# Expert slots regrouped by quarters, each quarter combined over its own range of tokens

### What is the reference?

```python
flat_e = topk_idx.reshape(-1)                     # 8 experts of each of 2048 tokens
onehot = jax.nn.one_hot(flat_e, E)                # E = 64
prior = jnp.cumsum(onehot, axis=0) - onehot
pos = jnp.take_along_axis(prior, flat_e[:, None], axis=1)[:, 0]
valid = pos < CAP                                 # CAP = 64
dispatch = zeros((E, CAP, h)).at[flat_e, min(pos, CAP-1)].add(tokens[tidx] * valid)
g = einsum('ech,ehi->eci', dispatch, gate_w)      # h = 128, i = 64
u = einsum('ech,ehi->eci', dispatch, up_w)
expert_out = einsum('eci,eih->ech', silu(g) * u, down_w)
contrib = expert_out[flat_e, pos_c] * (topk_w * valid)
output = zeros((t, h)).at[tidx].add(contrib)      # + a shared expert
x = x + 0.5 * output
```

### What was edited?

Each expert's 64 slots are cut into four quarters of 16. A block of 128 slots is now one quarter of the eight experts of a group, in place of two whole experts, and the one-hot of quarter q covers a range of tokens, `WINDOWS[q]`. The slots are brought back to the order of experts for gate and up (in the copy to `xgT`) and taken out of it again in the copy to `hT`; the down projection writes 32 partitions at a time. A slot whose token lies outside its quarter's range is marked in `far_token`, and the loop for the rest covers all 16 tiles, four at a time, up to the last marked token.

```diff
+WINDOWS = ((0, 320), (64, 512), (144, 640), (224, 768))
+    QS = CAP // 4
+    WIDTH = [hi - lo for lo, hi in WINDOWS]
+    W_AT = [sum(WIDTH[:q]) for q in range(5)]
...
-        near_onehot = bufA[:, 2 * 4 * P:2 * 4 * P + 4 * FT].bitcast(bf16).rearrange("p (k q t) -> p k q t", k=2, t=FT)
+        near_onehot = bufA[:, 8 * P:24 * P].bitcast(bf16).rearrange("p (k t) -> p k t", k=2)
...
-        slot_tile = sb("slot_tile", [P, CH, EC, CAP], bf16)
+        slot_tile = sb("slot_tile", [P, CH, 4, EC, QS], bf16)
...
                 def down(c):
...
-                    for k in range(4):
-                        last = mm(bank[6 + c % 2][:, k * C:(k + 1) * C], hT[:, c % 2, k * P:(k + 1) * P],
-                                  w_down[:, 4 * c + k, :], start=True, stop=True)
+                    for q in range(4):
+                        for k in range(4):
+                            at = k * P + q * 2 * QS
+                            last = mm(bank[6 + c % 2][k * 2 * QS:(k + 1) * 2 * QS, q * C:(q + 1) * C],
+                                      hT[:, c % 2, at:at + 2 * QS], w_down[:, 4 * c + k, :], start=True, stop=True)
...
                 def near_combine(c):
...
                     for b, cols in ((0, slice(0, NEAR)), (1, slice(NEAR, FT))):
-                        for q in range(4):
+                        covering = [q for q in range(4) if WINDOWS[q][0] < cols.stop and WINDOWS[q][1] > cols.start]
+                        for q in covering:
+                            t0, t1 = max(WINDOWS[q][0], cols.start), min(WINDOWS[q][1], cols.stop)
+                            at = W_AT[q] + t0 - WINDOWS[q][0]
                             for part in range(3):
-                                last = mm(bank[NEAR_BANK[b]][:, 0:cols.stop - cols.start], yw[:, 4 * c + q, part, :],
-                                          near_onehot[:, c % 2, q, cols],
+                                last = mm(bank[NEAR_BANK[b]][:, t0 - cols.start:t1 - cols.start],
+                                          yw[:, 4 * c + q, part, :], near_onehot[:, c % 2, at:at + t1 - t0],
...
-                with pe.Fori(FAST // 2, TILES // 2) as it:
-                    with pe.If(it * (2 * P) <= last_tile):
-                        for u in range(2):
-                            pe.wait_ge(s_foh[n], it * 2 + (u + 1))
+                with pe.Fori(0, TILES // 4) as it:
+                    with pe.If(it * (4 * P) < last_tile):
+                        for u in range(4):
+                            pe.wait_ge(s_foh[n], it * 4 + (u + 1))
                             for j in range(PAIRS):
                                 last = mm(bank[6][:, 0:3 * C], far_onehot[:, j, :], yw[:, j, :, :],
                                           start=(j == 0), stop=(j == PAIRS - 1))
...
-                    nc.scalar.copy(xgT[:, c % 2, :], bank[0][:, :]).then_inc(s_xgT, 1)
+                    nc.scalar.copy(xgT[:, c % 2, :].rearrange("p (e q s) -> p q e s", e=EC, q=4),
+                                   bank[0][:, :].rearrange("p (q e s) -> p q e s", q=4, e=EC)).then_inc(s_xgT, 1)
...
-                        nc.scalar.copy(hT[:, k % 2, :], bank[4][:, :]).then_inc(s_hT, 1)
+                        for e2 in range(2):
+                            last = nc.scalar.copy(hT[:, k % 2, :].rearrange("p (j q e s) -> p j q e s", j=4, q=4, e=2)[:, :, :, e2, :],
+                                                  bank[4][:, :].rearrange("p (j e q s) -> p j q e s", j=4, e=2, q=4)[:, :, :, e2, :])
+                        last.then_inc(s_hT, 1)
...
-                    last = vec.tensor_scalar(near_onehot[:, k % 2, q, :], iota_near.rearrange("p i t -> p (i t)"),
+                    last = vec.tensor_scalar(near_onehot[:, k % 2, W_AT[q]:W_AT[q + 1]],
+                                             iota_near.rearrange("p i t -> p (i t)")[:, WINDOWS[q][0]:WINDOWS[q][1]],
                                              token[:, j:j + 1], None, ALU.is_equal)
...
-                        for e2 in range(2):
-                            q = slice(e2 * CAP, (e2 + 1) * CAP)
-                            o = C + e2 + 4 * c * (ROW + 2)
-                            w = bufB[q, o:o + 3 * (ROW + 2) + 1:ROW + 2]
-                            last = vec.tensor_tensor(wslot[q, 4 * c:4 * c + 4], w, picked[q, 4 * c:4 * c + 4, 2], ALU.mult)
-                        last.then_inc(s_wsl, 1)
+                        j = slice(4 * c, 4 * c + 4)
+                        step(vec.tensor_tensor(wown[:, :, :], rows[:, j, C + EC * c:C + EC * (c + 1)],
+                                               own_f.unsqueeze(1).to_broadcast([P, 4, EC]), ALU.mult))
+                        step(vec.tensor_reduce(wslot[:, j], wown[:, :, :], AX, ALU.add))
+                        vec.tensor_tensor(wslot[:, j], wslot[:, j], picked[:, j, 2], ALU.mult).then_inc(s_wsl, 1)
...
-                        vec.tensor_reduce(far[:, :], picked[:, :, 1], AX, ALU.max).then_inc(s_fart, 1)
+                        # in_window, below, far_token: five operations on 128 x 32
+                        vec.tensor_reduce(far[:, :], far_token[:, :], AX, ALU.max).then_inc(s_fart, 1)
```

More of the change, by code:

```diff
@@ L53, in macaron_block @@
         tri_f, before_f, own_f = piece(P), piece(P), piece(EC)
-        tile_start, ones_col, slot_half = piece(1), piece(1), piece(1)
+        tile_start, ones_col = piece(1), piece(1)
+        slot_half, window_lo, window_hi = piece(4), piece(4), piece(4)
         iota = piece(P)
@@ L89, in macaron_block @@
         xgT = bufA[:, 0:2 * 4 * P].rearrange("p (k s) -> p k s", k=2)
-        near_onehot = bufA[:, 2 * 4 * P:2 * 4 * P + 4 * FT].bitcast(bf16).rearrange("p (k q t) -> p k q t", k=2, t=FT)
+        near_onehot = bufA[:, 8 * P:24 * P].bitcast(bf16).rearrange("p (k t) -> p k t", k=2)
+        assert W_AT[4] <= 16 * P
         rows = bufB[:, :].rearrange("p (j c) -> p j c", c=ROW)
@@ L122, in macaron_block @@
         wslot = sb("wslot", [P, PAIRS])
+        wown = sb("wown", [P, 4, EC])
+        in_window = sb("in_window", [P, CH, 4])
+        below = sb("below", [P, CH, 4])
+        far_token = sb("far_token", [P, PAIRS])
         hs = sb("hs", [P, 2, 512])
@@ L500, in ffn @@
                         pe.wait_ge(s_cmp, CH * n + c - 1)
-                    pairs = [slot_tile[:, c, 2 * q:2 * q + 2, :].rearrange("p e s -> p (e s)") for q in range(4)]
+                    pairs = [slot_tile[:, c, q, :, :].rearrange("p e s -> p (e s)") for q in range(4)]
                     for q in range(4):
@@ L570, in near_combine @@
                     for b, cols in ((0, slice(0, NEAR)), (1, slice(NEAR, FT))):
-                        for q in range(4):
+                        covering = [q for q in range(4) if WINDOWS[q][0] < cols.stop and WINDOWS[q][1] > cols.start]
+                        for q in covering:
+                            t0, t1 = max(WINDOWS[q][0], cols.start), min(WINDOWS[q][1], cols.stop)
+                            at = W_AT[q] + t0 - WINDOWS[q][0]
                             for part in range(3):
-                                last = mm(bank[NEAR_BANK[b]][:, 0:cols.stop - cols.start], yw[:, 4 * c + q, part, :],
-                                          near_onehot[:, c % 2, q, cols],
-                                          start=(c == 0 and q == 0 and part == 0),
-                                          stop=(c == CH - 1 and q == 3 and part == 2))
+                                last = mm(bank[NEAR_BANK[b]][:, t0 - cols.start:t1 - cols.start],
+                                          yw[:, 4 * c + q, part, :], near_onehot[:, c % 2, at:at + t1 - t0],
+                                          start=(c == 0 and q == covering[0] and part == 0),
+                                          stop=(c == CH - 1 and q == covering[-1] and part == 2),
+                                          skip_group_check=True)
                         if c == CH - 1:
@@ L1026, in one_hot_tiles @@
                 def one_hot_tiles(c):
-                    vec.tensor_tensor(slot_tile[:, c, :, :],
-                                      is_from[:, c, :].unsqueeze(1).to_broadcast([P, EC, CAP]),
-                                      own[:, :].unsqueeze(2).to_broadcast([P, EC, CAP]), ALU.mult).then_inc(s_slt, 1)
+                    vec.tensor_tensor(slot_tile[:, c, :, :, :],
+                                      is_from[:, c, :].rearrange("p (q s) -> p q s", q=4).unsqueeze(2).to_broadcast([P, 4, EC, QS]),
+                                      own[:, :].unsqueeze(1).unsqueeze(3).to_broadcast([P, 4, EC, QS]),
+                                      ALU.mult).then_inc(s_slt, 1)
                 one_hot_tiles(0)
@@ L1040, in slots @@
                         vec.scalar_tensor_tensor(out=room[:, q], in0=got[:, :, 0], scalar=-1.0,
-                                                 in1=slot_half.to_broadcast([P, 4]), op0=ALU.mult, op1=ALU.add)\
+                                                 in1=slot_half, op0=ALU.mult, op1=ALU.add)\
```

(39 more changed lines are left out.)

### What did one profiled run look like?

How to read it: one execution, slowest core, us unless ns; L and a number is a source line. 1 busy time by engine, 2 the same in 40 slices (tenths; PEclk the granted TensorE clock), 3 DMA queues, 4 the chain that set the end, 5 groups by cost and what they waited for, 6 DMA issues and landing times.

```text
span 532.3 us, 11203 instructions
## 1 busy us (share of the span) xinstructions
PE 444.7 (84%) x3248; PEld 309.9 (58%) x3248; DVE 332.2 (62%) x1424; ACT 316.1 (59%) x999; POOL 199.0 (37%) x250
## 2 busy tenths in 40 slices
PE   0935799985699999999999999999999565579996
PEld 0734667652356666666676766666675445367763
DVE  4778576654666565565665656556566387676663
ACT  1547433321278778787787877877888462833331
POOL 2004774003064372643644536336232000677300
PEclk9965699995589999999999999999999895579998
DMA  8951322000111111111101010110100021122102
GB/s 266 411 154 40 82 75 53 1 1 1 25 36 41 31 31 31 30 39 26 35 24 40 20 41 20 39 40 20 40 22 20 2 80 40 48 79 75 39 1 80
DMA packets 24066, 29.04 MB, mean 55 GB/s; under 512 B 7888, under 2 KB 18256, under 8 KB 23760
## 3 DMA queue, kind: packets, MB, share of 16 engines
q1 hardware_dynamic: 20800, 21.41, 14.1%
q0 software_dynamic: 3072, 6.30, 4.5%
q10 hardware_dynamic: 144, 0.76, 0.4%
HBM read 15.87 MB, written 4.19 MB: 38 GB/s over the span
## 4 chain that ended last, share of the span: by engine, by line
PE 67%; DVE 12%; ACT 6%; issue 6%; POOL 5%; DMA 3%; DVEq 0%; ACTq 0%; SPq 0%; POOLq 0%
PE bank L573 12%; PE bank L686 9%; PE bank L664 8%; PE bank L655 5%; PE bank L637 5%; PE bank L652 5%; PE bank L698 5%; POOL bufB L348 5%; PE bank L622 4%; PE bank L673 4%; DVE bufB L1232 3%; PE bank L560 2%; PE bank L536 2%; PE bank L472 2%; DVE xn L966 2%
## 5 line engine op out<-in xcount | busy, mean ns | idle before, releaser
L348 POOL DMA_INDIRECT bufB<-gather_table,token_u x64 | 65.1, 1017 | 95.4 <-DVE token_u L1052 76.8
L871 ACT COPY bufB<-bank 128x384 f32<-128x384 f32 x128 | 61.4, 479 | 46.4 <-PE bank L664 36.3
L1232 DVE TENSOR_TENSOR bufB<-bank,bufB 128x256 f32<-128x256 f32 x64 | 27.2, 424 | 91.7 <-PE bank L655 81.8
L382 POOL TENSOR_TENSOR inv_wide<-rinv,const 128x256 f32<-128x256 f32 x64 | 48.9, 765 | 79.0 <-DVE rinv L1223 77.9
L664 PE MATMUL bank<-const,bufC 128*128 128x128 f32 x384 | 68.7, 288 | 0.0
L373 POOL TENSOR_TENSOR bufA<-bufA,const 128x512 f32<-128x512 f32 x32 | 43.4, 1358 | 59.2 <-DMA bufA<-bufA 59.2
L573 PE MATMUL bank<-bufA,bufB 128*128 128x512 bf16 (+1 forms) x384 | 64.7, 326 | 0.0
L864 ACT ACTIVATE bufC<-bufB,nmax 128x256 f32<-128x256 f32 x128 | 63.9, 499 | 0.0
L664 PEld LDWEIGHTS bank<-const,bufC 128*128 128x128 f32 x384 | 41.8, 141 | 34.8 <-issue 28.2
L862 ACT ACTIVATE bufC<-bufB,nmax 128x128 f32<-128x128 f32 x128 | 52.1, 407 | 11.7 <-DVE nmax L1242 11.2
L1242 DVE CUSTOM_DVE_ANT_0 bufB<-bank,const 128x256 f32<-128x256 f32 x128 | 53.6, 419 | 0.0
(11 more groups left out here) (138 smaller groups left out, 906.7 us busy)
## 6 DMA issues: line engine op xcount, KB each, us to landing
bufA<-bufA SPq DMA_DIRECT2D x128, 64.0 KB, 2.0
w_gu<-gate_up_dram SPq DMA_DIRECT2D x1, 4096.0 KB, 12.7
w_down<-down_dram SPq DMA_DIRECT2D x1, 2048.0 KB, 17.6
gather_table<-xn SPq DMA_DIRECT2D x2, 1024.0 KB, 10.9
x<-x_dram SPq DMA_DIRECT2D x4, 256.0 KB, 6.4
gather_table<-wdense SPq DMA_DIRECT2D x2, 512.0 KB, 4.2
bufB<-gather_table,token_u POOLq DMA_INDIRECT x64, 2.7
const<-shape_constants_dram ACTq DMA_DIRECT2D x1, 741.5 KB, 5.1
```

The costliest lines, as they stand in the source:

```text
L348: nc.gpsimd.indirect_dma_start(out=rows[:, j, :], out_offset=None, in_=table, in_offset=bass.IndirectOffsetOnAxis(ap=token_u[:, j:j + 1], ...
L871: nc.scalar.copy(pT[:, h % 4, :], bank[4 + h % 2][:, 0:3 * P]).then_inc(s_pt, 1)
```

### How long did it take before?

| what | value |
|---|---|
| time, median of 3 runs | 536.96 us (534.38 to 537.87) |
| profiled execution, its own time | 534.21 us |
| its span in the profile | 532.3 us |
| TensorE matmul (PE) busy | 444.7 us (84%) |
| VectorE (DVE) busy | 332.2 us (62%) |
| ScalarE (ACT) busy | 316.1 us (59%) |
| GpSimd (POOL) busy | 199.0 us (37%) |
| share of L573 (the combine) in the chain that ended last | 12% |

### Did it help?

Change in run time: -3.0%.

| what | before | after |
|---|---|---|
| time, median | 535.67 us (4 runs) | 519.39 us (4 runs, 518.85 to 520.86) |
| ratio to before, 95% interval | 1 | 0.9698 (0.9651 to 0.9745) |
| span of the profiled execution | 532.3 us | 517.4 us |
| first expert stage: first gather to the last transposes (L603, now L621) | 45.72 to 116.68: 70.96 us | 45.69 to 106.55: 60.86 us |
| second expert stage, the same | 455.59 to 526.35: 70.76 us | 449.20 to 511.00: 61.80 us |

The time fell by 16.3 us (3.0%) and lies inside the range. The expert stages became shorter by 10.1 and 9.0 us, the attention between them, which the change does not touch, longer by 3.7, and what follows the last transposes longer by 0.45 (5.95 to 6.4): 14.9 us of span. The own times of the two profiled executions differ by 14.7 us (534.21 to 519.51), a little less than the medians.

The account below looks back on a forecast made before the run. TensorE was taken to set the pace in the second half of each expert stage. Combine 24 us less, down 6 and stage ends 2 given back: 16 us off, so 521 us, range 510 to 534.

Parts of the forecast that it names:

- 24 us less combine: TensorE's combine, both expert stages: one-hot columns 3072 to 1808, 3.90 us to about 2.4; 16 x 1.5 = 24 us removed.
- 6 us more down: Down projection as 16 products of 32 columns: 1.6 us, taken between 1.09 and 2.04; +0.5 on six groups a stage.
- 2 us more waiting at the ends of the stages: End of each expert stage: last combine waits for its split; 1.1 us lost per stage, 2 us in all.
- The combine is on the path in all eight groups of a stage: Both expert stages: TensorE sets the pace, so all eight combines count, the last two back to back.
- the faster side: Gathers in the expert stages: 4.96 us a group, below a group's some 5.95 us, so they take nothing back.
- The wait that was named: Last combine of a stage: its split takes 3.5 us, the combine before covers only 2.4; 1.1 us lost.
- the slack: VectorE and ScalarE: the split copy to hT, added slot-weight operations and narrower one-hots fit in their slack.
- The attention between: Attention between the two expert stages: the prediction gave no term for any change in its time.
- A slot outside its range: Loop for the rest: one such slot costs four whole tiles, 43 us in one stage, 564 us; slower by over 1%: 0.16.

### Why was the prediction right in the sum, and which of its terms were not?

The forecast was 521 us, as 24 us less combine, 6 us more down and 2 us more waiting at the ends of the stages. Measured were 519.39 us against 535.67. The main cause is the one that was named: **the combine on TensorE multiplies 1808 one-hot columns for a group of slots in place of 3072, and takes 2.31 us in place of 3.90.** Sixteen combines make 25.5 us. With the regrouping kept and all ranges set back to 768 tokens, the kernel took 538.35 us, so the ranges bring 19 us and the regrouping by itself none. With TensorE's ranges kept and only VectorE's one-hots made over all 768 tokens again, it took 519.07 us, so nothing measurable of it comes from VectorE.

- **The combine is on the path in all eight groups of a stage: right until the end of the stage.** A group went from 6.95 to 5.36 us, by what the combine lost, and TensorE stayed without a break in the steady part. The gathers, four in 5.0 us, remained the faster side, as forecast. In the kernel after, the chain holds the first five combines and the last; behind the sixth and the seventh TensorE stood 0.3 and 1.2 us, so part of what these two lost came back as waiting, which is counted below with the ends.
- **Down would take 1.6 us a group and give 6 us back: wrong, nothing was given back.** This is the step that failed most, and the term of the sum that was mis-sized: 6 us put, about nothing measured. It was sized halfway between full overlap of the column groups (1.09 us) and a fixed 64 ns for each of 32 records (2.04 us). Measured were 1.01 us, or 32 ns a record; with the transposes next to it the pair went from 1.53 to 1.60 us. The floor was read off gate and up, where two column groups alternate, and was no floor. With the 16 products issued so that four in a row fall on the same 32 columns, down took 2.39 us and the kernel 537.19: the sixteen products cost nothing more because neighbours in the order fall on different column groups and overlap. The Trainium skill ("TensorE: Matmul & The Clock Gate", Part 3, Measured speedup vs the span model) gives a speedup of 2.38 times for three products of 32 columns on different column groups. The trace agrees in kind: with four groups the two orders here differ by 2.4 times (2.39 to 1.01), and three were not run.
- **The ends of the stages would cost 2 us in all: too little, they cost 4.3, and the starts 2.1 more.** The wait that was named came as put: the split of the last group took 3.5 us (100.39 to 103.85) and the last combine waited 1.2 us for it. But from the last transposes of hidden values to those of the stage's result the stage saved 2.65 us (13.25 to 10.60) where three shorter combines would give 4.8: 2.15 lost in each stage where 1.1 was put. The rest is the last down waiting 0.3 us for the copy to `hT`, which stands behind a cast in ScalarE's order and was forecast to stay in the slack, that down itself, 0.2 us longer in the chain, and the copy of the first bank, which the shorter combine of the second bank no longer hides. The 2.1 us at the start the forecast left out: the first combine began 24.1 and 25.1 us after the first gather, 23.6 and 23.4 before. There the rows of the third group were transposed 18.2 and 18.8 us after the first gather, where it had been 17.3 in both stages. The traces show what lay beside it: in both stages after the change a packet of 16 KB on a queue for instructions began 16.0 and 16.2 us after the first gather, while the last gather of the third group was under way, and that gather's own packets were done at 17.9 and 18.0, in place of 16.95 in both stages before, when such a packet came at 18.5 and 13.7. No run moved the packet alone, so this cause is not shown.
- **The attention between, which the change does not touch, would stay: wrong, it grew by 3.7 us.** The forecast put nothing for it. The lead of the kernel after over the one before was 10.1 us at the end of the first expert stage, 9.2 at the start of the attention's first batch, 5.0 behind the loop's two turns and 6.4 at the second stage's first gather. The turns are the most of it, 4.2 us: at both VectorE stood 2.9 us with nothing to wait for, which it had not done before. With 64 one-element memsets at the start of its program, where it waits for x anyway, the gaps went and the kernel took 515.35 us. So where the loop lies in the engine's instruction stream makes the gaps, and the change had moved it by altering VectorE's program ahead of it. The Trainium skill ("Runtime: NRT & Kernel Launch", Instruction fetch mechanics) says that a taken branch to a page outside the two in the instruction memory has to wait for a fetch. The traces agree: the gap stands at the turn only, and one queue for instructions moved 40 packets in the changed kernel, 30 before and 31 with the memsets. That VectorE stood because of these fetches is not shown, as the profile does not name the engine that a packet was for.
- **A slot outside its range would make it slower, 43 us for one entry of the loop: it did not happen, and the price was too low.** No product of the loop ran in the profiled execution. Entered once in the first stage with nothing to add, it cost 50 us (569.14).

The sum came out right by luck in part, because misses of both signs met: 6 us that down did not take, against 4.4 us more at the ends and starts, 3.7 in the attention and 0.45 at the very end, with 1.5 more from the combine. In terms of the span: 25.5 less, 6.4 + 3.7 + 0.45 more, and next to nothing from down, is 15.0 us; 14.9 were seen.

### What carries over to other kernels?

When one-hot products dominate a stage, sort what the rows hold so that each block of rows can only hit a narrow range, and cut the product's columns to it: here 41% fewer columns took 41% off the combine, and all of it showed while TensorE was the engine without a break. Sixteen narrow products in place of four wide ones cost nothing here as long as neighbours in the order fell on different column groups (1.01 us for 1.09), and 1.4 us a group when they did not: check the order. After any change that adds instructions ahead of a loop, look at the idle time before the loop's first instruction on every engine: if it says "issue", moving the code by some harmless instructions may give the time back, here 4 us of 519.

### What did the runs show of the hardware?

- VectorE: 2.7 to 3.0 us of standing at each turn of a loop, present in five kernels whose VectorE program has the same length (5.4 to 5.7 us in two waits) and absent in two with a shorter or longer one, with the loop's own instructions unchanged. One queue for instructions moved 40 packets in each of the five, 30 and 31 in the two.
- TensorE: 16 f32 products of 32 weight columns and 128 moving columns took 1.01 us when neighbours went to different column groups, and 2.39 us when four in a row went to the same one.
- Gathers by indirect DMA: in the eleven expert stages of these seven kernels in which a 16 KB packet on a queue for instructions began 15.5 to 16.6 us after the first gather, the twelfth gather's packets were done 17.2 to 18.0 us after the first gather began; in the other three, where the packet came earlier or later, 16.9 to 17.0. The two go together in time; no run tried more.
- VectorE's comparison of 4096 elements, bf16 in and out with both operands broadcast, took 4.42 us: 1.08 ns an element, against 1.35 (0.69 us for 512) for the f32 passes it had been priced by.
- TensorE's clock came back later after the shorter stage. In stretches of 5 us that begin 30.3 us after the stage's last transposes before the change (147 to 152) and 35.5 us after them in the changed kernel (142 to 147), the granted clock was 0.68 and 0.80, and at full level (2.4 GHz) in the next, with the stretch ahead of each at 0.50 (1.2 GHz). Taken as one step from 0.50 to 1.00 inside the stretch, it rose some 33.5 us behind the stage's end before and 37.4 after. Of the lead of 10.1 us at the end of the stage 9.2 were left at the first batch's end (192.59 to 183.39); whether the clock cost the 0.9 us was not tried.
